# Longest key of each head by a TensorE and VectorE route, and attention scores over 32-row strips with query rows shuffled in place

**Profiler page.** One profiled execution on the slowest core, in us unless ns is written; L12 is line 12 of the kernel. 1 busy time (PEld: TensorE's weight loads), 2 busy tenths in 40 slices (PEclk: granted clock), 3 DMA queues, 4 the chain that ended last, 5 costly groups with the idle time before them and its releaser, 6 DMA issues.

```text
span 154.9 us, 3334 instructions; the slowest of 8 cores (151.9 to 154.9 us)
## 1 busy us (share of the span) xinstructions
PE 130.0 (84%) x1121; PEld 76.5 (49%) x1121; DVE 104.0 (67%) x426; ACT 97.7 (63%) x166; POOL 28.3 (18%) x45
## 2 busy tenths in 40 slices
PE   6666610499999999999999999999999689598980
PEld 2125300134454465644444555554574579396980
DVE  3689789005676755979899662569956976957642
ACT  4254490068877978676888798778894525536460
POOL 2394000600200011020241000014100240611110
PEclk9999995579999999999999999999999969959999
DMA  4840000000000241000000000000000010000001
GB/s 89 202 122 0 2 0 0 4 0 0 0 4 0 70 97 43 2 0 4 0 6 0 0 4 2 0 4 0 0 4 2 0 34 0 6 0 0 34 34 49
DMA packets 2677, 3.17 MB, mean 20 GB/s; under 512 B 352, under 2 KB 2144, under 8 KB 2656
## 3 DMA queue, kind: packets, MB, share of 16 engines
q1 hardware_dynamic: 2656, 2.91, 7.2%
HBM read 2.12 MB, written 0.79 MB: 19 GB/s over the span
## 4 chain that ended last, share of the span: by engine, by line
PE 60%; DVE 21%; issue 8%; ACT 4%; DMA 2%; POOL 1%; SPq 1%; DVEq 0%
PE banks L723 20%; PE banks L706 17%; DVE q L1043 5%; PE banks L811 4%; PE banks L648 3%; PE banks L778 2%; DVE q_rows L1034 2%; PE banks L734 2%; DMA x_all<-x 2%; PE banks L796 2%; ACT e_buf L892 2%; PE banks L768 2%; DVE xn L571 1%; PE banks L784 1%; PE banks L749 1%
## 5 line engine op out<-in xcount | busy, mean ns | idle before, releaser
L892 ACT ACTIVATE e_buf<-banks 128x1024 f32<-128x1024 f32 x64 | 65.3, 1026 | 24.6 <-PE banks L706 22.6
L723 PE MATMUL banks<-e_buf,v_aug 128*32 128x256 f32 x512 | 41.4, 398 | 8.7 <-issue 8.5
L706 PE MATMUL banks<-q,k 128*128 128x256 f16 x256 | 39.6, 278 | 2.9 <-ACT e_buf L892 2.1
L706 PEld LDWEIGHTS banks<-q,k 128*128 128x128 f16 x256 | 20.6, 98 | 29.3 <-issue 20.5
L564 POOL TENSOR_TENSOR rstd<-var_eps,minus_half 128x2 f32<-128x2 f32 (+2 forms) x18 | 12.3, 684 | 88.5 <-DVE var_eps L961 88.4
L723 PEld LDWEIGHTS banks<-e_buf,v_aug 128*32 128x32 f32 x512 | 10.4, 109 | 22.0 <-issue 18.2
L1090 DVE COPY u_sb<-banks 128x256 f32<-128x256 f32 x16 | 6.8, 422 | 12.7 <-PE banks L723 12.5
L1043 DVE COPY q<-q_rows 32x512 f16<-32x512 f16 (+1 forms) x36 | 12.3, 341 | 1.2
L571 DVE TENSOR_SCALAR xn<-x_all,mean_var,rstd 128x128 f32<-128x128 f32 x32 | 9.9, 346 | 1.0 <-POOL rstd L564 0.8
L948 DVE BATCH_NORM_STATS2 stats<-x_all 128x6 f32<-128x128 f32 x32 | 7.8, 283 | 1.9 <-DMA x_all<-x 1.6
L648 PE MATMUL banks<-ident,xn 128*128 128x128 f32 x32 | 7.0, 300 | 1.9 <-DVE xn L571 1.9
(11 more groups left out here) (128 smaller groups left out, 197.6 us busy)
## 6 DMA issues: line engine op xcount, KB each, us to landing
k<-halves_dram SPq DMA_DIRECT2D x8, 64.0 KB, 2.2
rest_in<-w_rest SPq DMA_DIRECT2D x1, 448.0 KB, 6.9
out<-x_all SPq DMA_DIRECT2D x3, 128.0 KB, 1.9
attn_in<-w_attn SPq DMA_DIRECT2D x1, 277.0 KB, 3.5
x_all<-x SPq DMA_DIRECT2D x2, 128.0 KB, 2.8
select_in<-select SPq DMA_DIRECT2D x1, 256.0 KB, 4.0
x_all<-x SPq DMA_DIRECT2D x1, 256.0 KB, 5.8
halves_dram<-hi SPq DMA_DIRECT2D x1, 128.0 KB, 2.4
```

The lines of the kernel that those rows point to most:

```text
L706: last = nc.tensor.matmul(s_buf[pair][:, h, r * u.width:(r + 1) * u.width], k16[:, u.b, q, (kt0 + r) * P:(kt0 + r + 1) * P], q16[:, q * HQ ...
L723: last = nc.tensor.matmul(to[32 * h:32 * h + 32, 0:u.width], v_aug[:, u.b, kt, q * HQ + h, :], e_buf[:, n % E_BUFS, h, r * u.width:(r + 1) ...
L892: nc.scalar.activation(e_buf[:, n % E_BUFS, 2 * pair:2 * pair + 2, :], s_buf[pair], ACT.Exp, scale=SCALE_A / SPLIT ** 2).then_inc(HA.exp_d ...
```

**Old kernel.**

| what | value |
|---|---|
| time, median of 3 runs | 156.49 us (156.31 to 156.64) |
| span of the profiled execution, slowest core (2) | 154.9 us (cores 151.9 to 154.9); its own time is not listed apart from the three above |
| TensorE matmul busy | 130.0 us, 84% |
| VectorE busy | 104.0 us, 67% |
| ScalarE busy | 97.7 us, 63% |
| POOL busy | 28.3 us, 18% |
| TensorE busy tenths, 40 slices | `6666610499999999999999999999999689598980` |
| ScalarE busy tenths | `4254490068877978676888798778894525536460` |
| granted TensorE clock, tenths | `9999995579999999999999999999999969959999` |
| chain that ended last, by engine | PE 60%, DVE 21%, issue 8%, ACT 4%, DMA 2%, POOL 1% |

**Task.**

```python
qk = layernorm(x) @ qk_w.T + qk_b ; v = layernorm(x) @ v_w.T + v_b     # split in 16 heads of 8
norms = norm(qkh); max_norm = max(norms, over the 512 tokens)           # "longest key of each head"
xk = qkh * (0.75 / maximum(max_norm, 1e-12)); nk2 = sum(xk * xk)
hk = concat[xk, 0.5 - nk2, 0.5 - nk2*nk2] @ hash_a >= 0                 # one bit per token and head
hq = (qkh / norms) @ hash_a[:8] >= 0                                    # one bit per token and head
scores = qkh @ qkh.T / sqrt(8) + where(hq[:, None] == hk[None, :], 0, -10000)
x = x + softmax(scores) @ vh
x = x + ffn(layernorm(x)); x = x + causal_attention(layernorm(x)); x = x + ffn(layernorm(x))
```

**Modification.** The longest key no longer comes from POOL. TensorE also makes the squared norms with a head on each of 16 partitions (`by_head`), VectorE takes their maximum along the row and puts it on a diagonal, and a small product with a matrix of ones (`pre_len`) spreads it to all partitions, where VectorE takes the reciprocal. The four products of a pair each read 32 rows of `k16` and `q16` in place of 128; `q16` is written by the shuffle itself, for both batches, and the copies, their zero fill on POOL and the waits around them are gone. POOL's fill of the pads of `v_aug` stays. The general path, which does not run here, keeps POOL's maximum. Semaphore and constant declarations are cut from the diff.

```diff
@@ -96,7 +96,7 @@
 
 SLOTS = {"pre_sel 2": 0, "pre_n2 0": 0, "pre_v 0": 1.3, "pre_bits 0": 2.6, "pre_sel 3": 3.7, "pre_sel 4": 3.8, "fold": 17.1,
          "pre_norm 2": 13.2, "pre_xn 2": 13.9, "pre_turn 2": 15.9, "pre_proj 2": 18.8, "pre_sq 2": 20.5, "pre_sel 5": 27.4,
-         "pre_n2 1": 24.2, "pre_v 1": 25.1, "pre_bits 1": 27.9, "pre_sel 6": 33.4, "pre_sel 7": 38.9, "pre_sel 8": 39.8,
+         "pre_n2 1": 24.2, "pre_len 0": 0.6, "pre_len 1": 24.8, "pre_v 1": 25.1, "pre_bits 1": 27.9, "pre_sel 6": 33.4, "pre_sel 7": 38.9, "pre_sel 8": 39.8,
          "v_bias 0": 0.5, "v_bias 1": 39}
 VECTOR_SHIFT = {"c_aggr 0": -0.1, "c_k": 0.3, "c_k 2": 0.3, "c_norm": -0.2, "c_pturn 1 2": 0.1, "c_pturn 1 3": -0.9,
                 "c_pturn 4 3": 0.1, "c_pv 1 2": 0.2, "c_pv 2 1": 0.1, "c_q": 3.8, "c_q 0": -0.2, "c_q 3": -0.1,
...
@@ -152,7 +152,7 @@
 class Plan:
 
 
-    BANKS = {"pre_turn": 1, "pre_proj": 1, "pre_sel": 1, "pre_n2": 1, "pre_v": 2, "comb": 1, "f_turn": 1, "f_k": 1, "f_r": 1,
+    BANKS = {"pre_turn": 1, "pre_proj": 1, "pre_sel": 1, "pre_n2": 2, "pre_len": 1, "pre_v": 2, "comb": 1, "f_turn": 1, "f_k": 1, "f_r": 1,
              "f_v": 1, "c_turn": 1, "c_q": 1, "c_k": 1, "c_v": 1, "c_score": 1, "c_pturn": 1, "c_pv": 1}
 
     def __init__(self, units, rest, timed, work_banks, vector_shift={}, scalar_shift={}):
...
@@ -266,8 +261,7 @@
 
     units = [(0, 0, 2, ()), (0, 2, 2, ()), (1, 0, 2, ()), (1, 2, 2, ())]
     first = [("pre_norm", 0), ("pre_norm", 1), ("pre_xn", 0), ("pre_turn", 0), ("pre_xn", 1), ("hash_weights",), ("pre_turn", 1),
-             ("hash_sums",), ("zeros", 0), ("pre_proj", 0), ("pre_proj", 1), ("pre_sel", 0), ("pre_sq", 0), ("pre_sel", 1), ("pre_sq", 1),
-             ("zeros", 1), ("zeros", 2), ("zeros", 3)]
+             ("hash_sums",), ("pads",), ("pre_proj", 0), ("pre_proj", 1), ("pre_sel", 0), ("pre_sq", 0), ("pre_sel", 1), ("pre_sq", 1)]
     timed = [(-1, step) for step in first]
     timed += [(slot, tuple(name.split()[:1]) + tuple(map(int, name.split()[1:]))) for name, slot in SLOTS.items()]
     quads = []
...
@@ -363,12 +358,13 @@
         lo = sb("lo", [P, NB, L], F16)
         qk_sq = sb("qk_sq", [P, NB, L])
         k16 = sb("k16", [P, NB, NQ, L], F16)
-        q_rows = sb("q_rows", [P, 2, L], F16)
-        q16 = sb("q16", [P, HEADS, L], F16)
+        q16 = sb("q16", [P, NB, NQ, L], F16)
         vd = sb("vd", [P, NB, T, D])
         dots = sb("dots", [P, NB, T, HEADS])
         n2 = sb("n2", [P, NB, T, HEADS])
         n2_max = sb("n2_max", [P, NB, 3, HEADS])
+        head_longest = sb("head_longest", [HEADS, NB, 1])
+        longest_diag = sb("longest_diag", [HEADS, NB, HEADS])
         longest_rec = sb("longest_rec", [P, NB, HEADS])
         key = sb("key", [P, NB, 8, T, HEADS])
         hq = sb("hq", [P, NB, 2, T, HEADS])
...
@@ -507,7 +505,9 @@
             if name == "pair":
                 return [(HA.exp_done, 2 * step[5] + step[4] + 1)]
             if name == "pre_n2":
-                return [(HA.n2_read, step[1] + 1)]
+                return [(HA.n2_read if k == 0 else HA.diag_ready, step[1] + 1)]
+            if name == "pre_len":
+                return [(HA.longest_ready, step[1] + 1)]
             if name == "pre_v":
                 return [(HA.v_ready, 2 * step[1] + k + 1)]
             if name == "comb":
...
@@ -599,17 +599,8 @@
                     pool.wait_ge(HA.xn_ready, pieces_through(b))
                     nc.gpsimd.tensor_tensor(x_all[:, b], x_all[:, b], attn_in[:, ATTN_VB:ATTN_VB + D].unsqueeze(1).broadcast_to((P, T, D)),
                                             ALU.add).then_inc(HA.biased, 1)
-                elif name == "zeros":
-
-                    q = step[1]
-                    nc.gpsimd.memset(q16[:, q * HQ:(q + 1) * HQ].rearrange("p h n -> p (h n)").bitcast(F32), 0.0).then_inc(zeros_ready, 1)
-                    if q == 0:
-                        nc.gpsimd.memset(v_aug[:, :, :, :, VW:32].rearrange("p k t h n -> p (k t h) n"), 0.0).then_inc(pads_ready, 1)
-                elif name == "pre_n2":
-                    b = step[1]
-
-                    pool.wait_ge(HA.n2_max_ready, b + 1)
-                    nc.gpsimd.partition_all_reduce(n2_max[:, b, 2, :], n2_max[:, b, 1, :], P, RMAX).then_inc(HA.longest_ready, 1)
+                elif name == "pads":
+                    nc.gpsimd.memset(v_aug[:, :, :, :, VW:32].rearrange("p k t h n -> p (k t h) n"), 0.0).then_inc(pads_ready, 1)
                 elif name == "pre_bits":
                     b = step[1]
 
...
@@ -676,12 +667,21 @@
                 elif name == "pre_n2":
 
                     b = step[1]
+                    by_head = free_bank(pe, plan, step, 1)
+                    pe.wait_ge(HA.sq_ready, pieces_through(b))
+                    nc.tensor.matmul(by_head[0:HEADS, 0:L], n2_of[:], qk_sq[:, b, :], start=True, stop=True).then_inc(HA.rows_summed, 1)
                     to = free_bank(pe, plan, step)
-                    pe.wait_ge(HA.sq_ready, pieces_through(b))
                     for t in range(T):
                         last = nc.tensor.matmul(to[:, t * HEADS:(t + 1) * HEADS], qk_sq[:, b, t * P:(t + 1) * P], n2_of[:],
                                                 start=True, stop=True)
                     last.then_inc(HA.n2_summed, 1)
+                elif name == "pre_len":
+
+                    b = step[1]
+                    to = free_bank(pe, plan, step)
+                    pe.wait_ge(HA.diag_ready, b + 1)
+                    nc.tensor.matmul(to[:, 0:HEADS], ones_row, longest_diag[:, b, :],
+                                     start=True, stop=True).then_inc(HA.longest_spread, 1)
                 elif name == "pre_v":
 
                     b = step[1]
...
@@ -700,12 +700,14 @@
                     j = 2 * n + pair
                     wait(pe, HA.exp_done, j - 1)
                     pe.wait_ge(*k16_at(u.b, selects_through(u.b, q, kt0 + u.keys_a_bank - 1)))
-                    pe.wait_ge(HA.q16_ready, HQ * (selects_through(u.b, q, u.ts.stop - 1) - 1) + 2 * (pair + 1))
+                    pe.wait_ge(HA.q16_ready, selects_through(u.b, q, u.ts.stop - 1))
+
                     for r in range(u.keys_a_bank):
                         for h in range(2):
+                            own = slice(32 * (2 * pair + h), 32 * (2 * pair + h) + 32)
                             last = nc.tensor.matmul(s_buf[pair][:, h, r * u.width:(r + 1) * u.width],
-                                                    k16[:, u.b, q, (kt0 + r) * P:(kt0 + r + 1) * P],
-                                                    q16[:, q * HQ + 2 * pair + h, u.cols], start=True, stop=True)
+                                                    k16[own, u.b, q, (kt0 + r) * P:(kt0 + r + 1) * P],
+                                                    q16[own, u.b, q, u.cols], start=True, stop=True)
                     last.then_inc(HA.scores, 1)
                 elif name == "pv":
 
...
@@ -967,7 +969,6 @@
             ad, nk2, t1, t2, e, bb, a2, ab = work
             rec = longest_rec[:, b:b + 1, :].broadcast_to((P, T, HEADS))
             ch.inc(nc.vector.scalar_tensor_tensor(ad, dot, -1.0, dot, ALU.mult, ALU.max))
-            ch.inc(nc.vector.reciprocal(longest_rec[:, b, :], n2_max[:, b, 2, :]))
             ch.sync()
             ch.inc(nc.vector.scalar_tensor_tensor(nk2, n2_of_token, U_HASH ** 2, rec, ALU.mult, ALU.mult))
             ch.inc(nc.vector.tensor_tensor(e, ad, dot, ALU.mult))
...
@@ -1029,18 +1030,7 @@
 
                     dve.wait_ge(*k16_at(b, step[1] + 1))
                     swapped = [DH * (0, 2, 1, 3)[r // DH] + r % DH for r in range(32)]
-                    rows = q_rows[:, step[1] % 2, 0:tiles * P]
-                    wait(dve, HA.q16_ready, HQ * (step[1] - 1))
-                    nc.vector.stream_shuffle(rows, k16[:, b, q, cols], swapped).then_inc(HA.rows_ready, 1)
-                    dve.wait_ge(HA.rows_ready, step[1] + 1)
-
-
-                    if b == 0:
-                        dve.wait_ge(zeros_ready, q + 1)
-                    wait(dve, HA.scores, plan.pairs_through(b - 1, q))
-                    for h in range(HQ):
-                        own = slice(32 * h, 32 * h + 32)
-                        nc.vector.tensor_copy(q16[own, q * HQ + h, cols], rows[own, :]).then_inc(HA.q16_ready, 1)
+                    nc.vector.stream_shuffle(q16[:, b, q, cols], k16[:, b, q, cols], swapped).then_inc(HA.q16_ready, 1)
                 elif name == "hash_weights":
 
                     dve.wait_ge(attn_loaded, 16)
...
@@ -1057,12 +1047,18 @@
                     dve.wait_ge(attn_ready, 1)
                 elif name == "pre_n2":
                     b = step[1]
+                    dve.wait_ge(HA.rows_summed, b + 1)
+                    ch.inc(nc.vector.reduce_max(head_longest[:, b, :], bank_of(plan, step, 1)[0:HEADS, 0:L], AX_X))
+                    ch.sync()
```

(27 more changed lines are left out.)

**Outcome.** New time over old: 0.9487, so faster.

The changed kernel takes 149.09 us, the median of 5 runs (147.30 to 152.44), against 156.49 us before: a ratio of 0.9487, with a 95% interval from 0.9421 to 0.9552. It is faster, but by 7.4 us and not by the 19.5 us of the prediction, and it lies above the range.

What follows compares the result with a forecast made beforehand. The prediction took the attention stage to be bound by a wait at its start, then by TensorE, with ScalarE capping the gain. 156.5 - 9.5 (start) - 9 (score products) - 1 (copies) = 137 us, range 131 to 144 us.

Steps and rivals of the forecast that it cites:

- The start: Wait ahead of the value products: without POOL's maximum they begin near 19.5 to 20.5 us, saving 9 to 10 us.
- The loop: Attention loop: 32-row score products side by side free about 20 us of TensorE, counted as 9; vanished copies give 1 more.
- added work: Products and reductions added for the new route to the longest key: cost under 1 us.
- the cap: Attention loop: ScalarE, busy 12.27 of 15 us, limits the gain to 16 us at most.
- The end: Stretch behind the last exponential: stays at some 35 us.
- The way to a slower kernel: Loop: thinner products lower the clock, value products take 1.08 us, not 0.57; 30 us more, about 176 us; slower 0.04.

**Why the prediction was right in direction and wrong in size.**

The main cause of the gain of 7.4 us (156.49 to 149.09) is the earlier start of the attention loop. Its first value products, those of the exponentials with the values, began at 19.9 to 21.2 us, where they had begun at 28.0 to 29.3 us: the wait behind POOL's maximum is gone, and so are the copies on VectorE ahead of the hash bits. The thinner score products did not shorten the loop on six of eight cores, because TensorE's clock stood at its lower level, 1.2 GHz, for 17 to 20.5 us of it. With 7 full products of zeros put into the gap ahead of the loop the clock stayed up, and the kernel took 142.25 us.

**The start, forecast at 9 to 10 us.** The prediction took POOL's 7.57 us of idle time behind the maximum to belong to the maximum, and expected the first value products at 19.5 to 20.5 us. About the idle time it was right: with the maximum gone POOL adds the bias at 10.3 us; with only the score products changed and the maximum kept, POOL stood still for 7.31 us behind it again. The saving was 8.2 us between the two slowest cores, 8.8 us between the medians. But that it came so near was in part luck, as the forecast gave the whole of it to the maximum and 1 us to the copies. With the maximum gone and the 128-row products and their copies left in, the value products began at 23.3 to 25.8 us, 3.4 us earlier than before by medians; with the maximum kept and the copies gone, 4.0 us earlier; with both gone, 8.8 us. The copies ahead of the bits took VectorE 3.15, 0.97 and 1.24 us in the kernel before.

The Trainium skill, "GPSIMD Engine Reference", section 2.1 "Instruction dispatch", says that the first call to a freshly loaded kernel of this engine pays a code load of about 6 us. The trace has 6.6 to 7.6 us of idle time behind the call, ahead of ordinary operations, and it does not stop at the first: the second maximum of the kernel before, at 60.92 us, has it too. What fills it no view shows.

```profile
60.92 0.39 POOL L612 PARTITION_ALL_REDUCE n_max<-n_max  x1 [6.03 <-ACT vd L885]
68.75 1.30 POOL L579 TENSOR_TENSOR v_aug<-vd,v_aug 128x256 f32<-128x256 f32 x2 [7.44 <-issue]
```

**The loop, forecast at 9 us for the score products and 1 us for the copies.** This is the step that failed. From first to last value products, medians of the cores, the kernel before took 89.7 us and the changed one 90.3 us: a gain of nothing. Two things were missed, the clock and the size at the higher clock.

- *The clock, 8.4 us, of which the kernel before had paid 1.9 us too.* The prediction took the higher level for granted in the loop and gave the lower one only to a rare slow case. In fact a short wait ahead of the loop (1.72 us, after a stretch in which TensorE was busy 1.9 to 3.1 of 4 us) was enough for the fall on seven of eight cores, and the thin products then did not bring the clock back for 10 to 20 us with TensorE busy for 19.96 of 20 us. The one core whose clock stayed up took 81.8 us for the loop and 137.4 us in all, against 142.9 to 145.5 us. That the rows of the score products decide is seen from both sides: with the score products changed and the maximum kept, the clock came back 18.3 to 20.3 us after the loop began on seven cores, with 128-row products, in the kernel before, 3.4 to 6.2 us after. Eight products on all rows in the midst of the low stay ended it at 30 to 33.5 us, where it had lasted to 39 to 41.4 us on six cores. Filling the wait of the kernel before gained only 2 us. What ended the low stay without such help, after 10 us on one core and after 17 to 20.5 us on six, no run isolates.
- *The size at the higher clock, 6.0 us and not 10.* With products of zeros put into the wait ahead of the loop in both kernels, so that the clock stayed up, the loop took 87.8 us before (median) and 81.8 us after. Part of the shortfall is the new route to the longest key, whose added work the prediction put at under 1 us. With the clock up throughout, it made the loop 1.7 to 1.8 us longer: 81.8 us against 80.1 with the maximum left to POOL (32-row products in both), 89.6 against 87.8 (128-row products in both). For the second batch its added products stand in TensorE's stream in the midst of the loop, the larger of them here, in the changed kernel with the wait filled:

```profile
42.29 1.03 PE L672 MATMUL banks<-qk_sq,n_of 128*16 128x512 f32 x2
```

  The thinner products and the missing copies so gave 7.7 us and not 10. The four score products of two heads went from 0.54 to 0.32 us in the chain of waits, not to half, so TensorE got back about 0.22 us for each of 58 such steps, 12.8 us, where the prediction had 20. And where nothing else is placed in the stream, 0.32 and 0.57 us of products are less than the 1.03 us of an exponential, so TensorE waits for ScalarE. The waits (who waited for whom, us in total, times, longest), in the changed kernel with the wait filled, over the loop:

```profile
PEld banks L708 <- ACT e_buf L898: 11.1, 26, 0.8
```

  and in the kernel before, over its loop:

```profile
PEld banks L706 <- ACT e_buf L892: 4.1, 10, 0.4
```

  The prediction had named ScalarE as the cap; it was felt well before ScalarE was full, which in this loop was busy for 67.39 of 82 us. How the remaining 2.3 us split between these two was not measured apart.

**The end, forecast to stay at about 35 us.** Right: from the start of the last value products to the end of the span 34.1 us before and 34.2 after, by medians.

**The way to a slower kernel.** The prediction named the right mechanism here, thinner products and the lower clock, with value products at 1.08 us, and gave all slower outcomes together 4%. It erred in treating it as all or nothing, 30 us through the whole loop. It came for a part of the loop on seven of eight cores, took 6.8 us (149.09 against 142.25, which holds the price of the inserted products), and left the kernel faster. That belonged into the likeliest case: the kernel before already showed the fall in the wait ahead of the loop, and no row showed that thin products would end it.

The Trainium skill, "TensorE: Matmul & The Clock Gate", section "What's actually happening", has the clock set by how busy the engine has been recently. The traces agree where the products use all rows and do not for these: TensorE is as busy in the profile on the core that stays low (19.96 of 20 us) as on the one that stays up (20.81 of 21 us).

**What to carry to other kernels.**

Before products are made thinner, look in the granted clock for where it stands at its lower level and what brings it back: the products that you thin out may be the ones that did. A short wait ahead of a stretch of thin products can cost several times its length; here 7 useless full products in a wait of 1.7 us took 6.8 us off the kernel, and such a filling is worth a try with the change. Work moved to a busy engine has its price where it lands in the stream: the product and the reductions that replaced POOL's maximum cost 1.7 us within the loop. Where two parts of a change meet in one wait, time them together as well as apart: here the longest key alone gave 2.4 us, the score products alone (with the copies gone) 4.0, and both with the clock kept up 14.6 (142.25 against 156.82 us).

**What the runs showed of the hardware.**

- In a loop that is nearly all products on 32 columns or 32 rows of the array, a TensorE whose busy time was full stayed at a granted clock of 0.50 for up to 20.5 us, and the same loop left a clock of 1.00 where it was, for all its 82 us.
- Whether the clock fell in the short wait differed from core to core of one execution: seven fell and one did not, and the core that did not was busy 1.91 of 4 us from 16 to 20 us, no more than cores 1 and 2 with 1.91 and 1.90 and less than core 3 with 2.94. Nor does the length of the wait tell them apart: with score products on 32 rows, POOL's maximum kept and most of the wait filled with products of zeros, the clock fell on a core that still waited 1.73 us and not on one that waited 1.88 us.
- Score products of two heads on two strips of 32 rows took 0.32 us for four, against 0.54 us for four on 128 rows: 1.7 times as fast. The Trainium skill, "TensorE: Matmul & The Clock Gate", section "Measured speedup vs the span model", gives 3.07 times for four strips at 512 columns; no run here had products on four strips of rows at once.
- POOL was idle for 6.6 to 7.6 us behind each maximum across partitions, the first and the second of a kernel, on all cores of the four profiles that have one; behind the first stood an operation whose inputs had long been there.
